# A graph network's dense pass with its stages further apart, and its edge sort in one sweep over tiles of 128 edges

## The chip, the cores and the metric

The kernel runs on one core of a Trainium2 chip. The metric is the device time of one execution in microseconds; of several runs the median is given. A core has five engines that run side by side and meet through semaphores: TensorE (matmuls into PSUM), VectorE, ScalarE, GpSimd (here almost only indirect transfers) and SyncE (which issues plain transfers).

## The reference

50,000 nodes with 128 numbers each, 25,000 edges, sorted by destination in the input. Four graph layers follow each other, each added to its input and normalised over the 128 numbers:

```python
edge_index = jnp.stack([src, dst])
x = _layernorm(x + L0(x, src, dst, edge_attr_4, edge_attr_10, ...))   # tensor-product messages, sum by dst
x = _layernorm(x + L1(x, W, b, src, dst))                             # mean of neighbours, linear, relu
x = _layernorm(x + L2(x, edge_index, W, attn, bias))                  # attention, both directions + loops
x = _layernorm(x + L3(x, node_vec, src, dst, edge_type_64, edge_weight, ...))  # attention over messages
```

A node without edges needs no neighbour: for it each layer is a product with fixed weights. That is what the dense pass computes, for all nodes. For the sums over edges the kernel needs the edges in the order of their destination (25,000 records, `rec_d`), and for layer 2 the 50,000 ends of edges in the order of their node (`rec_c`).

## The kernel before

`build_program` emits the stages one behind the other, with a barrier of all engines between them: the constants (`build_constants`), the dense pass (`build_isolated`, names beginning with iso), the sort (`build_sort`), and the four layers over sorted records, which the change leaves as they are but for two details.

**Loops.** `run_chunks(eng, n, ring, lags, body)` writes each engine's program: step i of an engine handles chunk i - k for each lag k of its list, so stages of different chunks stand in one step. `slot` is the chunk's place in a ring of `ring` buffers. Steps up to two rings are written out, the middle is a loop. There is no scheduler: each engine works in the order in which its `step` is written, and waits on semaphores.

**Constants.** SyncE loads some 60 weight pieces, many with strided rows. TensorE and VectorE combine them after the last has landed.

**Dense pass.** 98 chunks of 512 nodes, four rows of a chunk in each partition. Per chunk: SyncE loads `x_in`; TensorE transposes it (L165, `ps_xT`), ScalarE copies that to `xT` (L584); TensorE multiplies with `WZ` (L531, `ps_z`, 256 columns per 128 nodes); ScalarE sums squares (L565) and makes with Ln and Exp the factors `rstd` (L593 to L596); VectorE scales to `x1` (L623) and `h` (L626), adds them to `y2` (L631) and takes the statistics of the second normalisation; then VectorE's `shift` (L615) and ScalarE's normalised rows into `row2` (L576); TensorE transposes them (L165, `ps_x2T`), ScalarE copies to `x2T` (L590), TensorE multiplies with `W2x` and adds the bias (L646, L647, `ps_w`), ScalarE copies that to `row2` (L653, L654), and SyncE stores `x1` and `row2`. The lags are 0 (T0), 1 (Z1), 2 (X1), 3 (T2) and 4 (W2); `xT`, `x2T` and `y2` have two buffers, `rstd`, `shift` and `mv` one. One Exp per step makes both normalisations' factors. In the same stage GpSimd loads the four words of each edge (destination, source, type, weight), 25 columns at a time with one word per partition and edge, and gathers `node_vec[dst]` into `w_nv` by 200 indirect transfers of 125 rows (L507).

**Sort.** It is a counting sort. A node's number is split into a lane (its low 7 bits) and a quotient (391 values). A tile is `LE` = 125 edges, one per partition; a group is `GT` = 4 tiles. For the histogram VectorE makes two one-hot matrices per tile and key (L885, L886, with 128 and 391 columns) and TensorE multiplies them into PSUM, 400 times (L824). From the prefix sums comes `base`. Then two sweeps of 200 tiles: k = 0 over destinations, k = 1 over sources. Per tile TensorE adds the tile's one-hots to the running table in PSUM (L837, `sort_run`), ScalarE copies the table to `running` (L866), TensorE picks each edge's row of the table with the one-hot of its lane, `oh_row` (L848, fp32; with k = 0 a second one for `base`), and VectorE multiplies the result with the one-hot of the quotient and adds it up, with `rank` (L932, how many equal keys stand earlier in the tile), to the record's place (L945). Once a group VectorE makes `oh_row` from the keys' copy in all partitions (L923, L925) and fills the records (L957 to L969), and GpSimd scatters them: with k = 0 four to `rec_c` and four to `rec_d` (L805, L809), with k = 1 four to `rec_c`. Records and keys have two buffers.

Of the kernel before, what the change touches and what calls it, by code (L numbers as in the profile page):

```python
# [23 lines left out]
W_DST, W_SRC, W_TYPE, W_NV, W_EW, W_SH, W_LEN = 0, 1, 2, 3, 4, 5, 9  # L24
# [160 lines left out]
def build_constants(nc, P, g, A):  # L185
# [27 lines left out]
    with ExitStack() as ctx:  # L213
# [17 lines left out]
            Q.sem(n) for n in ("zeroed", "made", "loaded", "transposed", "turned", "combined", "centred", "flipped"))  # L231
        n_loads = [0]
        zero_first = ("Wsi", "g1", "g2", "o1", "o2", "o3", "fc1", "h1", "h2", "h3")
        with nc.Block() as block:
# [63 lines left out]

            @block.gpsimd
            def _(pool):  # L300
                for n in ("ident", "identb", "heads16", "heads32", "sel_sh", "sel_sh0", "pick16"):
                    nc.gpsimd.memset(w[n][:, :], 1.0)
# [109 lines left out]
def build_isolated(nc, g, w, T, A):  # L412
# [3 lines left out]
    T0, Z1, X1, T2, W2 = range(5)  # L416
    LAGS = [T0, Z1, X1, T2, W2]
    with ExitStack() as ctx:
        P = Phase(nc, ctx, "iso")
        R = 4  # L420
        x_in = P.sb("x_in", [128, R, TPC, D])
        xT, x2T = P.sb("xT", [128, 2, CH]), P.sb("x2T", [128, 2, CH])
# [4 lines left out]
        y2 = P.sb("y2", [128, 2, TPC, D])  # L427
        stats, mv = P.sb("stats", [128, 4, 6]), P.sb("mv", [128, TPC, 2])
        square = P.sb("square", [128, TPC])
        rstd = P.sb("rstd", [128, 2, TPC])  # L430
        shift = P.sb("shift", [128, TPC])
# [6 lines left out]
        ac_ = {k: P.sem("ac_" + k) for k in ("xT", "x2", "x2T", "row", "rstd")}  # L438
        ve_ = {k: P.sem("ve_" + k) for k in ("shift", "x1", "h", "stats")}
        made = P.sem("made")  # L440
        dst_loaded, words_loaded, nv_fetched = P.sem("dst_loaded"), P.sem("words_loaded"), P.sem("nv_fetched")
# [8 lines left out]

        def steps(cs):

            return next(c.i + k + 1 for c, k in zip(cs, LAGS) if c is not None)

        with nc.Block() as block:
            @block.sync
            def _(sp):
# [18 lines left out]
                run_chunks(sp, n, R, [T0, X1 + 2, W2 + 2], step)  # L476
# [4 lines left out]
            @block.gpsimd  # L481
            def _(pool):
                nc.gpsimd.memset(square[:, :], 1.0)
                nc.gpsimd.memset(rstd[:, :, :], 1.0)
                nc.gpsimd.memset(mv[:, :, :], 1.0)
                pool.drain()
                nc.gpsimd.memset(shift[:, :], 0.0).then_inc(made, 1)
                bound = pool.to_reg(N - 1)
                node_vec = A["node_vec"].rearrange("(n a) -> n a", a=1)

                def edges(t):
                    return t.rearrange("(j p) -> p j", p=g.LE)

                GN = 25

                def part(k):
                    return slice(k * GN, (k + 1) * GN)

                with nc.allow_non_contiguous_dma(reason="one word per edge"):
                    pool.dma_start(T.ends[:, 0, part(0)], edges(A["dst"])[:, part(0)]).then_inc(dst_loaded, 16)  # L500
                    for k in range(g.TT // GN):
                        pool.wait_ge(dst_loaded, 16 * (k + 1))
                        hold(pool, w)
                        if k + 1 < g.TT // GN:
                            pool.dma_start(T.ends[:, 0, part(k + 1)], edges(A["dst"])[:, part(k + 1)]).then_inc(dst_loaded, 16)
                        for j in range(k * GN, (k + 1) * GN):
                            pool.indirect_dma_start(T.nv[:, j:j + 1], None, node_vec,  # L507
                                                    bass.IndirectOffsetOnAxis(ap=T.ends[:, 0, j:j + 1], axis=0),
                                                    bounds_check=bound, oob_is_err=False).then_inc(nv_fetched, 16)
                        if k > 0:  # L510
                            pool.wait_ge(words_loaded, 16 * 3 * k)
                            hold(pool, w)
                        for word, name in ((T.ends[:, 1], "src"), (T.kind, "edge_type_64"), (T.ew, "edge_weight")):
                            pool.dma_start(word[:, part(k)], edges(A[name])[:, part(k)]).then_inc(words_loaded, 16)
                pool.wait_ge(nv_fetched, 16 * g.TT)
                pool.wait_ge(words_loaded, 16 * 3 * (g.TT // GN))

            @block.tensor
            def _(pe):
                mm = nc.tensor.matmul  # L520

                def step(cs):
                    t0, z1, _, t2, w2 = cs
                    if z1 is not None:
                        k = z1.slot % 2
# [4 lines left out]
                        for t in range(TPC):  # L530
                            last = mm(pair(ps_z[k])[:, t, :], xT[:, k, t * TILE:(t + 1) * TILE], w["WZ"][:, :],  # L531
                                      start=True, stop=True)
                        last.then_inc(pe_["z"], 1)
                    if w2 is not None:
# [4 lines left out]
                        project(nc, pair(ps_w), x2T[:, w2.slot % 2, :], w).then_inc(pe_["w"], 1)  # L539
                    if t0 is not None:  # L540
                        pe.wait_ge(x_loaded[t0.slot], t0.landed(16))

                        if t0.has(1):
                            pe.wait_ge(ac_["xT"], t0.count(1))
                        transpose4(nc, ps_xT, x_in[:, t0.slot], w["ident"]).then_inc(pe_["xT"], 1)
# [54 lines left out]
            def _(dve):  # L600
# [3 lines left out]
                def step(cs):  # L604
# [31 lines left out]
                    if x1c is not None:  # L636
                        ln_aggregate(nc, stats, mv, TPC)
# [1725 lines left out]
```

## Time and profile before

| | |
|---|---|
| median of 3 runs | 5938.83 us (5925.45 to 5940.6) |
| the profiled execution's own time | 5948.33 us |
| its span | 5946.6 us, 80,546 instructions |
| granted TensorE clock, mean | 0.754 of full speed |
| busy | TensorE 69%, VectorE 67%, ScalarE 45%, GpSimd 66% |

### The profile page before, as it was taken

To read this page: it belongs to the slowest core of one execution; us is meant where nothing else is said; L and a number is where in the kernel's file an instruction comes from. 1 tells how busy PE (TensorE), PEld (TensorE's weight loads), DVE (VectorE), ACT (ScalarE), POOL (GpSimd) and SP (SyncE) were. 2 spreads that over 40 slices of the span, in tenths; PEclk is the share of its full clock that TensorE was granted. 3 is DMA by queue.
4 is the path that set the end of the run, shared out by engine and by line. 5 is a ranking of instruction groups with operands and counts; after the bars stand their busy time and mean duration, and the time that the engine had idled before them with its cause. 6 is when DMAs were issued, how large, how long until landed. Compare 5 with 4: busy or idle time off the path is not lost. (4 is left out here: it accounts for less than half of the span.)

```text
span 5946.6 us, 80546 instructions
## 1 busy us (share of the span) xinstructions
PE 4100.9 (69%) x16666; PEld 2703.1 (45%) x16666; DVE 4008.9 (67%) x14863; ACT 2677.3 (45%) x6837; POOL 3941.7 (66%) x3628
## 2 busy tenths in 40 slices
PE   4777778666666579988687755555555555588886
PEld 2555552222222245544366645555555555344443
DVE  3555549777788768777555537777777777477776
ACT  3666650111122246665455534444444444355554
POOL 3454530677765577777677767777777777477775
PEclk9888879889888779888877765555555555688888
DMA  4666650122221177776433323333333332122221
GB/s 70 137 138 133 136 117 4 23 27 29 28 34 32 30 186 206 190 190 176 112 85 90 92 64 75 75 76 75 76 75 75 75 75 72 36 50 48 49 47 35
DMA packets 882113, 496.91 MB, mean 84 GB/s; under 512 B 569701, under 2 KB 786298, under 8 KB 881870
## 3 DMA queue, kind: packets, MB, share of 16 engines
q1 hardware_dynamic: 747150, 269.45, 19.7%
q0 software_dynamic: 134720, 225.09, 17.0%
q14 instruction: 196, 1.61, 0.1%
q8 instruction: 47, 0.77, 0.1%
HBM read 271.63 MB, written 251.10 MB: 88 GB/s over the span
## 5 line engine op out<-in xcount | busy, mean ns | idle before, releaser
L1067 POOL DMA_INDIRECT x<-l_out,l_to x784 | 796.0, 1015 | 288.9 <-issue 226.2
L1061 POOL DMA_INDIRECT l_xs<-x,l_of x588 | 619.8, 1054 | 271.5 <-issue 172.7
L805 POOL DMA_INDIRECT rec_c<-sort_out_c,sort_at_c x400 | 479.8, 1199 | 404.8 <-issue 288.7
L866 ACT ACTIVATE sort_running<-sort_run 128x391 f32<-128x391 f32 x399 | 198.4, 497 | 807.0 <-PE sort_run L837 807.0
L1777 PE MATMUL l_ps_cols<-l_pick,l_over 128*128 128x4 f32 x784 | 180.8, 301 | 544.6 <-DVE l_y L1946 542.4
L1061 POOL DMA_INDIRECT l_xd<-x,l_of x392 | 420.6, 1073 | 119.5 <-issue 118.0
L1061 POOL DMA_INDIRECT l_other<-row,l_of x392 | 397.3, 1014 | 129.5 <-issue 118.7
L1777 PEld LDWEIGHTS l_ps_cols<-l_pick,l_over 128*128 128x128 f32 x784 | 220.5, 341 | 560.4 <-issue 502.0
L1061 POOL DMA_INDIRECT l_own<-row,l_of x392 | 391.9, 1000 | 119.4 <-issue 119.4
L848 PE MATMUL sort_look<-sort_running,sort_oh_row 128*125 128x391 f32 x800 | 416.7, 609 | 0.0
L837 PE MATMUL sort_run<-sort_oh_quot,sort_oh_lane 125*128 125x391 bf16 x400 | 157.6, 394 | 363.5 <-DVE sort_oh_quot L886 362.2
L1797 PE MATMUL l_ps_step<-l_differ,l_spread_score 128*128 128x128 f32 x784 | 295.7, 481 | 124.1 <-ACT l_spread_score L1821 124.1
L837 PEld LDWEIGHTS sort_run<-sort_oh_quot,sort_oh_lane 125*128 125x128 bf16 x400 | 39.7, 99 | 653.9 <-DVE sort_oh_quot L886 653.7
L507 POOL DMA_INDIRECT w_nv<-node_vec,w_ends x200 | 254.3, 1272 | 60.9 <-issue 60.9
L886 DVE TENSOR_SCALAR sort_oh_quot<-sort_iota_q,sort_quot 125x391 bf16<-125x391 f16 x800 | 286.5, 358 | 0.0
L809 POOL DMA_INDIRECT rec_d<-sort_out_d,sort_at_d x200 | 238.4, 1192 | 60.9 <-issue 52.1
L1797 PEld LDWEIGHTS l_ps_step<-l_differ,l_spread_score 128*128 128x128 f32 x784 | 197.0, 311 | 163.4 <-ACT l_spread_score L1821 163.4
L885 DVE TENSOR_SCALAR sort_oh_lane<-sort_iota_l,sort_lane 125x128 bf16<-125x128 f16 x800 | 224.2, 280 | 69.5 <-issue 66.9
L531 PE MATMUL iso_ps_z<-w_WZ,iso_xT 128*128 128x256 f32 x784 | 266.1, 500 | 2.8 <-ACT iso_xT L584 2.8
L1067 POOL DMA_INDIRECT row<-l_out,l_to x196 | 213.3, 1088 | 68.1 <-issue 56.1
L945 DVE CUSTOM_DVE_ANT_0 sort_junk<-sort_look,sort_oh_quot,sort_rank 125x391 f32<-125x391 f32 x400 | 247.5, 619 | 15.5 <-PE sort_look L848 11.2
L615 DVE SCALAR_TENSOR_TENSOR iso_shift<-iso_mv,iso_rstd 128x4 f32<-128x4 f32 x98 | 15.9, 163 | 350.0 <-ACT iso_rstd L596 350.0
(384 smaller groups left out, 13312.6 us busy)
## 6 DMA issues: line engine op xcount, KB each, us to landing
row<-iso_row SPq DMA_DIRECT2D x98, 544.0 KB, 5.9
l_f_row<-row SPq DMA_DIRECT2D x48, 1024.0 KB
x<-l_f_y SPq DMA_DIRECT2D x96, 512.0 KB, 4.8
iso_x_in<-x SPq DMA_DIRECT2D x98, 256.0 KB
x<-iso_x SPq DMA_DIRECT2D x98, 256.0 KB
x_slot<-l_out SPq DMA_DIRECT2D x49, 256.0 KB, 2.8
x<-l_out,l_to POOLq DMA_INDIRECT x784, 2.3
l_xd<-x_slot SPq DMA_DIRECT2D x49, 256.0 KB
```

Source lines behind the costliest of these rows:

```text
L507: pool.indirect_dma_start(T.nv[:, j:j + 1], None, node_vec, bass.IndirectOffsetOnAxis(ap=T.ends[:, 0, j:j + 1], axis=0), bounds_check=boun ...
L531: last = mm(pair(ps_z[k])[:, t, :], xT[:, k, t * TILE:(t + 1) * TILE], w["WZ"][:, :], start=True, stop=True)
L805: pool.indirect_dma_start(T.rec_c, bass.IndirectOffsetOnAxis(ap=at_c[:, c.slot, t:t + 1], axis=0), out_c[:, c.slot, t, :], None, bounds_ch ...
L809: pool.indirect_dma_start(T.rec_d, bass.IndirectOffsetOnAxis(ap=at_d[:, c.slot, t:t + 1], axis=0), out_d[:, c.slot, t, :], None, bounds_ch ...
L848: ins = nc.tensor.matmul(ps_look[i][c.slot % 2][0:LE, 0:NQ], oh, tab, start=True, stop=True)
L885: v.tensor_scalar(oh_lane[:, s, :], iota_l[0:LE, :], col(lane, c), None, ALU.is_equal)
L886: v.tensor_scalar(oh_quot[:, s, :], iota_q[0:LE, :], col(quot, c), None, ALU.is_equal)\
L945: ins = v.tensor_tensor_reduce(junk[:, i, :], ps_look[i][c.slot % 2][0:LE, 0:NQ], oh_quot[:, c.slot % 4, :], 1.0, first, ALU.mult, ALU.add ...
L1061: pool.indirect_dma_start(out[:, c.slot, t, :], None, table, bass.IndirectOffsetOnAxis(ap=self.of[:, c.slot, which, t:t + 1], axis=0), bou ...
L1067: pool.indirect_dma_start(table, bass.IndirectOffsetOnAxis(ap=self.to[:, c.slot, t:t + 1], axis=0), rows[:, c.slot, t, :], None, bounds_ch ...
L1777: mm(over_rows[:, t, :], over[:, k, ts], pick[:, :], start=True, stop=True)
L1797: mm(ps_step[k][:, ts], spread_score[:, k, t, :], differ[:, :], start=True, stop=False)
```

## The change

The change has three parts, all in the code at once.

1. **The edges' words.** A tile is now 128 edges, and 512 consecutive edges make a group in which partition p holds edges 4p to 4p + 3. The 25,000 edges are padded to 25,088 (196 tiles) with node N. ScalarE's queue loads all words during the constants, four words per piece, and copies the keys to a padded table `keys` in memory. GpSimd only gathers `node_vec`, 196 times 128 rows.
2. **The dense pass.** The lags are 0, 2, 3, 4 (the factors of the second normalisation), 5, 6 (the copy to `x2T`), 7 and 8 (the copy out of `ps_w`). Rings are 8 instead of 4 deep; `xT`, `x2T` and `y2` have four buffers, `rstd1`, `rstd2`, `shift` and `mv` two, `ps_w` one as before. The order within a step differs on TensorE and ScalarE, and each normalisation has an Exp of its own.
3. **The sort.** One sweep handles both keys of a tile: two updates, two copies of tables, three looks. For two of the looks a product with `lift` (2^17 times the identity) raises the wanted element, and ScalarE adds it up with a Relu at bias -2^17; VectorE does the third as before. A group has 12 scatters, three per tile. The records' words lie ready in `words` and are copied at once; the record has the destination twice, so that both kinds of `rec_c` records are cut out of it.

In the layers, the index of the other end is clamped to N - 1 in the instruction that scaled it.

```diff
 @@ build_constants, a new block @@
+            @block.scalar
+            def _(act):
+                act.wait_ge(cleared, 1)
...
+                    for word, name in ((T.ends[:, 0, :], "dst"), (T.ends[:, 1, :], "src"), (T.kind[:, :], "edge_type_64"),
+                                       (T.ew[:, :], "edge_weight")):
+                        act.dma_start(word[:, 0:whole * TPC].rearrange("p (g t) -> p g t", t=TPC),
+                                      A[name][0:whole * CH].rearrange("(g p t) -> p g t", p=128, t=TPC))\
+                           .then_inc(edges_loaded, 16)
...
 @@ build_isolated @@
-    T0, Z1, X1, T2, W2 = range(5)
+    T0, Z1, X1, RT, T2, C2, W2, W3 = 0, 2, 3, 4, 5, 6, 7, 8
-        R = 4
+        R = 8
-        xT, x2T = P.sb("xT", [128, 2, CH]), P.sb("x2T", [128, 2, CH])
+        xT, x2T = P.sb("xT", [128, 4, CH]), P.sb("x2T", [128, 4, CH])
-                run_chunks(pe, n, R, LAGS, step)
+                run_chunks(pe, n, R, [T0, Z1, T2, W2], step)
-                    ac(rstd[:, :, :], rstd[:, :, :], ACT.Exp, scale=-0.5).then_inc(ac_["rstd"], 1)
-                run_chunks(act, n, R, LAGS, step)
+                    if z1 is not None:
+                        ac(rstd1[:, z1.slot % 2, :], rstd1[:, z1.slot % 2, :], ACT.Exp, scale=-0.5).then_inc(ac_["rstd1"], 1)
+                    if rt is not None:
+                        ac(rstd2[:, rt.slot % 2, :], rstd2[:, rt.slot % 2, :], ACT.Exp, scale=-0.5).then_inc(ac_["rstd2"], 1)
+                run_chunks(act, n, R, [T0, Z1, RT, T2, C2, W3], step)
-                run_chunks(dve, n, R, LAGS, step)
+                run_chunks(dve, n, R, [X1, T2], step)
 @@ build_sort, GpSimd @@
-                        pool.indirect_dma_start(T.rec_c, bass.IndirectOffsetOnAxis(ap=at_c[:, c.slot, t:t + 1], axis=0),
...
+                        for i, (table, lo, hi, bound) in enumerate(((T.rec_c, W_DST, W_DST + 2, bound_c),
+                                                                    (T.rec_d, 0, REC, bound_d),
+                                                                    (T.rec_c, W_SRC, W_SRC + 2, bound_c))):
+                            pool.indirect_dma_start(table, bass.IndirectOffsetOnAxis(ap=at[:, c.slot, i, t:t + 1], axis=0),
+                                                    out_d[:, c.slot, t, lo:hi], None, bounds_check=bound, oob_is_err=False)\
 @@ build_sort, TensorE @@
+                    mm(here[0], dst_row, running[:, c.slot % 2, 0, :], start=True, stop=True)
+
+                    mm(here[1], dst_row, base[:, 1, :], start=True, stop=False)
+                    mm(here[1], lift[:, :], oh_quot[:, s, 0, :], start=False, stop=True)
+                    mm(here[2], src_row, running[:, c.slot % 2, 1, :], start=True, stop=False)
+                    mm(here[2], lift[:, :], oh_quot[:, s, 1, :], start=False, stop=True).then_inc(looked, 1)
 @@ build_sort, ScalarE @@
+                        for k in range(2):
+                            last = ac(junk_a[:, k, :], ps_look[1 + k][done.slot % 2][0:LE, 0:NQ], ACT.Relu,
+                                      bias=less[:, 0:1], accum_out=found_a[:, gr.slot, k, t:t + 1])
+                        last.then_inc(summed, 1)
```

How the instructions stand on the engines. In the dense pass, one step of ScalarE in the full pipeline, before (names as above; `junk` and `square` take the squares and their sums):

```order
L565 ACTIVATE iso_junk,iso_square<-iso_ps_z 128x128 x4
L653 ACTIVATE iso_row<-iso_ps_w 128x4x136
L654 ACTIVATE iso_row<-iso_ps_w 128x4x8
L576 ACTIVATE iso_row<-iso_y,iso_shift,iso_rstd 128x128 x4
L584 ACTIVATE iso_xT<-iso_ps_xT 128x512
L590 ACTIVATE iso_x2T<-iso_ps_x2T 128x512
L593 ACTIVATE iso_rstd<-iso_square,w_eps 128x4
L594 ACTIVATE iso_rstd<-iso_mv,w_eps 128x4
L596 ACTIVATE iso_rstd<-iso_rstd 128x8
```

The same step of ScalarE after:

```order
L660 ACTIVATE iso_row<-iso_ps_w 128x4x136
L661 ACTIVATE iso_row<-iso_ps_w 128x4x8
L571 ACTIVATE iso_x2T<-iso_ps_x2T 128x512
L578 ACTIVATE iso_row<-iso_y,iso_shift,iso_rstd 128x128 x4
L586 ACTIVATE iso_xT<-iso_ps_xT 128x512
L590 ACTIVATE iso_junk,iso_square<-iso_ps_z 128x128 x4
L594 ACTIVATE iso_rstd<-iso_square,w_eps 128x4
L597 ACTIVATE iso_rstd<-iso_mv,w_eps 128x4
L600 ACTIVATE iso_rstd<-iso_rstd 128x4
L602 ACTIVATE iso_rstd<-iso_rstd 128x4
```

The squares have moved from the first place to behind the copies, the `x2T` copy from behind the rows to before them (it is now the previous chunk's), and the Exp has become two. In the sweep, one tile of TensorE before (the first sweep; `run` is the table in PSUM, `look` a result of picking from it):

```order
L837 MATMUL sort_run<-sort_oh_quot,sort_oh_lane 128x391
L848 MATMUL sort_look<-sort_running,sort_oh_row 125x391
L848 MATMUL sort_look<-sort_base,sort_oh_row 125x391
L837 MATMUL sort_run<-sort_oh_quot,sort_oh_lane 128x391
L848 MATMUL sort_look<-sort_running,sort_oh_row 125x391
```

and one tile of TensorE after:

```order
L852 MATMUL sort_run<-sort_oh_quot,sort_oh_lane 128x391 x2
L862 MATMUL sort_look<-sort_running,sort_oh_row 128x391
L864 MATMUL sort_look<-sort_base,sort_oh_row 128x391
L865 MATMUL sort_look<-sort_oh_quot,sort_lift 128x391
L866 MATMUL sort_look<-sort_running,sort_oh_row 128x391
L867 MATMUL sort_look<-sort_oh_quot,sort_lift 128x391
```

A tile has seven products instead of three (and two in the second sweep), of which three are fp32 looks. GpSimd's queue in the first sweep has two scatters per tile before:

```order
L805 DMA rec_c<-sort_out_c,sort_at_c 50178x2
L809 DMA rec_d<-sort_out_d,sort_at_d 25090x20
L805 DMA rec_c<-sort_out_c,sort_at_c 50178x2
L809 DMA rec_d<-sort_out_d,sort_at_d 25090x20
L805 DMA rec_c<-sort_out_c,sort_at_c 50178x2
```

and three per tile after, two of them to `rec_c`, of the same record buffer:

```order
L818 DMA rec_c<-sort_out_d,sort_at 50178x2
L818 DMA rec_d<-sort_out_d,sort_at 25090x20
L818 DMA rec_c<-sort_out_d,sort_at 50178x2 x2
L818 DMA rec_d<-sort_out_d,sort_at 25090x20
L818 DMA rec_c<-sort_out_d,sort_at 50178x2
```

The second sweep, with its 200 scatters, is gone.

## Rows read from the trace of the kernel before

**Rows 1.** Windows by stage: us; busy PE, PEld, DVE, ACT, POOL; clock, DMA share, GB/s.

```profile
73.00:886.00 813.00, 627.80 (x2744) 461.28 (x2744) 411.65 (x1764) 509.37 (x1876) 375.59 (x237) 0.84 0.62 133
886.00:1055.00 169.00, 136.74 (x402) 38.78 (x402) 164.71 (x813) 1.15 (x1) 2.24 (x12) 0.95 0.04 4
1055.00:1657.00 602.00, 383.27 (x1002) 170.99 (x1002) 470.53 (x2150) 99.98 (x201) 464.34 (x389) 0.90 0.23 28
1657.00:2078.00 421.00, 262.49 (x600) 102.22 (x600) 343.84 (x1453) 98.95 (x199) 253.84 (x212) 0.80 0.18 31
```

**Rows 2.** Timeline of a dense step: start us, us, engine, line, operation.

```profile
499.68 0.66 PE L165 MATMUL iso_ps_xT<-w_ident,iso_x_in 128*128 128x128 f32 x4
...
499.78 0.62 ACT L653 ACTIVATE iso_row<-iso_ps_w 128x544 f32<-128x544 f32 x1 [1.06 <-PE iso_ps_w L647]
...
500.38 1.64 ACT L576 ACTIVATE iso_row<-iso_y,iso_shift,iso_rstd 128x128 f32<-128x128 f32 x4
...
502.07 0.66 PE L165 MATMUL iso_ps_x2T<-w_ident,iso_row 128*128 128x128 f32 x4 [1.74 <-ACT iso_row L576]
...
502.57 1.98 PE L531 MATMUL iso_ps_z<-w_WZ,iso_xT 128*128 128x256 f32 x8
...
504.39 0.41 PE L646 MATMUL iso_ps_w<-w_W2x,iso_x2T 128*128 128x144 f32 x2
...
506.68 0.66 PE L165 MATMUL iso_ps_xT<-w_ident,iso_x_in 128*128 128x128 f32 x4
...
509.64 3.30 PE L531 MATMUL iso_ps_z<-w_WZ,iso_xT 128*128 128x256 f32 x8
```

**Rows 3.** Timeline of the first sweep, over the end of a group.

```profile
1303.19 0.34 PE L837 MATMUL sort_run<-sort_oh_quot,sort_oh_lane 125*128 125x391 bf16 x1 [0.32 <-DVE sort_oh_quot L886]
...
1303.37 0.82 PE L848 MATMUL sort_look<-sort_running,sort_oh_row 128*125 128x391 f32 x2
...
1304.03 0.82 PE L848 MATMUL sort_look<-sort_base,sort_oh_row 128*125 128x391 f32 x2
1304.34 1.19 POOL L809 DMA_INDIRECT rec_d<-sort_out_d,sort_at_d  x1 [0.30 <-issue]
...
1306.10 0.42 DVE L923 TENSOR_SCALAR sort_lane_row<-sort_key_row 128x500 int32<-128x500 int32 x1 [1.67 <-DMA sort_key_row<-dst]
...
1307.19 0.23 DVE L885 TENSOR_SCALAR sort_oh_lane<-sort_iota_l,sort_lane 125x128 bf16<-125x128 f16 x1
```

**Rows 4.** Timeline of the constants: SyncE's queue, TensorE's first transpose.

```profile
8.70 5.68 SPq L249 DMA_DIRECT2D w_h<-L_gnn_W_fc  x3
...
54.15 0.45 PE L329 MATMUL prep_pt<-w_ident,prep_l1w 128*128 128x128 f32 x1 [54.15 <-DMA prep_tcn<-L_gnn_time_coeff]
```

**Rows 5.** Timeline of the histogram.

```profile
949.85 5.46 PE L824 MATMUL sort_look<-sort_oh_quot,sort_oh_lane 125*128 125x391 bf16 x14
949.88 0.31 DVE L886 TENSOR_SCALAR sort_oh_quot<-sort_iota_q,sort_quot 125x391 bf16<-125x391 f16 x1
```

**Rows 6.** Groups on GpSimd by form (busy us, mean ns), one tile (min/median/max).

```profile
L1067 POOL DMA_INDIRECT x<-l_out,l_to x784 | 796.0, 1015 | 288.9 <-issue 226.2 <-ACT l_out L1474 30.3 <-ACT l_out L1848 22.9
...
L805 POOL DMA_INDIRECT rec_c<-sort_out_c,sort_at_c x400 | 479.8, 1199 | 404.8 <-issue 288.7 <-DVEq L970 116.1
...
L507 POOL DMA_INDIRECT w_nv<-node_vec,w_ends x200 | 254.3, 1272 | 60.9 <-issue 60.9
L809 POOL DMA_INDIRECT rec_d<-sort_out_d,sort_at_d x200 | 238.4, 1192 | 60.9 <-issue 52.1 <-DVEq L970 8.8
...
L1061 POOL DMA_INDIRECT l_own<-row,l_of x392: 995/999/1012, 3521.9 to 5031.3; - x196
```

**Rows 7.** Timeline of both sweeps: a look at the low level, two tiles.

```profile
1058.01 1.51 PE L848 MATMUL sort_look<-sort_running,sort_oh_row 128*125 128x391 f32 x2
...
1807.40 0.25 DVE L885 TENSOR_SCALAR sort_oh_lane<-sort_iota_l,sort_lane 125x128 bf16<-125x128 f16 x1 [0.35 <-issue]
...
1808.90 0.33 DVE L885 TENSOR_SCALAR sort_oh_lane<-sort_iota_l,sort_lane 125x128 bf16<-125x128 f16 x1 [0.20 <-issue]
```

More of the change, by code:

```diff
@@ L482, in _ @@
             def _(pool):
[L483 to L487, printed above, removed]
                 bound = pool.to_reg(N - 1)
                 node_vec = A["node_vec"].rearrange("(n a) -> n a", a=1)
[L491 to L514, printed above, removed]
+                for j in range(g.TT):
+                    pool.indirect_dma_start(T.nv[:, j:j + 1], None, node_vec,
+                                            bass.IndirectOffsetOnAxis(ap=T.ends[:, 0, j:j + 1], axis=0),
+                                            bounds_check=bound, oob_is_err=False).then_inc(nv_fetched, 16)
                 pool.wait_ge(nv_fetched, 16 * g.TT)
-                pool.wait_ge(words_loaded, 16 * 3 * (g.TT // GN))
             @block.tensor
@@ L522, in step @@
                 def step(cs):
-                    t0, z1, _, t2, w2 = cs
+                    t0, z1, t2, w2 = cs
+                    if t0 is not None:
+                        pe.wait_ge(x_loaded[t0.slot], t0.landed(16))
+                        if t0.has(1):
+                            pe.wait_ge(ac_["xT"], t0.count(1))
+                        transpose4(nc, ps_xT, x_in[:, t0.slot], w["ident"]).then_inc(pe_["xT"], 1)
                     if z1 is not None:
-                        k = z1.slot % 2
                         pe.wait_ge(ac_["xT"], z1.count())
@@ L538, in step @@
                             pe.wait_ge(ac_["row"], w2.count(1))
[L539 to L545, printed above, removed]
+                        project(nc, pair(ps_w), x2T[:, w2.slot % 4, :], w).then_inc(pe_["w"], 1)
                     if t2 is not None:
@@ L601, in _ @@
                 v = nc.vector
[L602 removed]
                 def step(cs):
[L605 to L606 removed]
+                    x1c, t2 = cs
                     dve.drain()
[L609 to L610 removed]
                     if t2 is not None:
[L613 to L615 removed]
+                        dve.wait_ge(ac_["rstd2"], t2.count())
+                        if t2.has(2):
+                            dve.wait_ge(ac_["x2"], t2.count(2))
+                        k = t2.slot % 2
+                        v.scalar_tensor_tensor(shift[:, k, :], mv[:, k, :, 0], -1.0, rstd2[:, k, :], ALU.mult, ALU.mult)\
                          .then_inc(ve_["shift"], 1)
@@ L753, in step @@
                     c = cs[0]
-                    k = step.k
-                    first = c.i - k * (TT // GT)
-                    if not isinstance(first, int):
-                        first = sp.snap(first)
-                    start = first * GE if isinstance(first, int) else sp.snap(first * GE)
+                    start = c.i * GE
+                    last = isinstance(start, int) and start + GE > g.E
+                    if not isinstance(start, int):
+                        start = sp.snap(start)
@@ L773, in _ @@
-                for step.k in range(2):
-                    run_chunks(sp, TT // GT, 2, [0], step, base=step.k * (TT // GT))
+                    hold(sp, w)
+                    for k in range(2):
+                        sp.dma_start(key_row[:, c.slot, k, :], edges(T.keys[k]).partition_broadcast(128))\
+                          .then_inc(keys_landed[c.slot], 16)
+                    if c.slot_used():
+                        sp.wait_ge(scattered[c.slot], c.landed(16 * 3 * GT, 1))
+                    hold(sp, w)
```

458 lines of the change are left out of this document (238 added, 220 removed).

## The prediction

> **What bounds the kernel now.** I read the windows by stage first, because the page's shares average over stages with different limits [rows 1]. The change touches the constants (before 73 us), the dense pass over the nodes (73 to 886), the histogram of the sort (886 to 1055) and its two sweeps (1055 to 1657, 1657 to 2078). The reader is to see that in the dense pass no engine is busy over 77%, at a granted clock of 0.84, and that GpSimd is busy 464 of 602 us in the first sweep but 254 of 421 in the second.
>
> Then the timeline of one dense step, from one group of TensorE's `xT` transposes to the next, 499.68 to 506.68: 7.0 us [rows 2]. It is a ring through two engines. The `w` products (504.39) release the row copy on ScalarE (499.78 one step earlier), behind it ScalarE makes the normalised rows (500.38), for which TensorE has sat idle 1.74 us when it transposes them (502.07); the copy of that transpose must be there before the next `w`, and `z` (502.57) fills only the middle. In the next step `z` takes 3.30 us (509.64) instead of 1.98: that is the 1.2 GHz level of the clock against the 2.4 GHz one. The mean step is 813 / 98 = 8.3 us. So two costs lie above the engines' work: the ring's idle time, and the stretches at the low level that follow steps in which TensorE waited.
>
> Then the sort. In the first sweep a scatter on GpSimd takes 1.19 us after 0.30 of issue [rows 3]; 400 of them at 1.49 to 1.50 make 600 us, the whole window. VectorE even waits there for keys, 1.67 us before a group [rows 3]. In the second sweep 200 scatters are 300 us and the window is 421: the chain of one-hots, TensorE and VectorE sets the time, 2.1 us per tile.
>
> **The constants.** Eleven loads go on ScalarE's queue beside SyncE's loads, the last of which TensorE's first transpose waits for at 54.15 [rows 4]. Three SyncE loads of 3,200 four-byte runs take 5.68 us, 1.9 each [rows 4]. The four big new loads have 6,144 runs of 16 bytes each: at the same price per run 3.6 us, 15 in all. Bounds: 0, as there are 50 us to hide them in, and 15 if they delay every other load. I take 4 us, nearer to the lower, since the two queues issue side by side.
>
> **The dense pass.** Nothing of the engines' work goes but the one-word loads; the Exp is split in two. ScalarE is busy 509 / 98 = 5.2 us a step [rows 1], with the second Exp 5.3. TensorE at the high level: 0.5 + 0.5 for the transposes (502.07 to 502.57), `z` 1.82 (to 504.39), `w` 2.29 (to 506.68): 5.1 us. VectorE 412 / 98 = 4.2, with its drains below 5. With the new distances every product that an engine consumes was made a step earlier, except two: ScalarE's rows feed TensorE's transposes in the same step, and the single buffer of `w` must be copied out before the next `w`. Behind `w` (2.3) come the transposes and `z` (2.8), during which the copy (0.62) fits. So the two engines are level, and TensorE's busy share goes from 77% to about 90%, which should keep it at the high level most of the time (the nearest row is the histogram's, 81% busy and a granted clock of 0.95 [rows 1]). Bounds for a step: 5.2 (no wait left) and 7.0 (today's step at the high level). I take 5.8, near the engines' sum, with a tenth for handovers and short falls of the clock. The pipeline is eight deep instead of four: 106 steps, 90 full ones (522 us) and 16 partial ones at half of today's mean, 4 us (64), and 6 for the first load and the last stores: 592 us instead of 813, **-221** (bounds -275 and -113). The DMA engines have room: share 0.62 today [rows 1], with the one-word loads in it. GpSimd's 196 gathers of `nv` need 196 x 1.3 = 255 us and stay hidden.
>
> **The histogram.** 392 pairs of one-hots instead of 400, at 5.46 / 14 = 0.39 us [rows 5]: -3; six copies into `words`: +2. **-1**.
>
> **The merged sweep.** 196 tiles with three scatters each: 588 against 600 now. Transfers of 125 rows cost 1.19 to 1.27 us on GpSimd; those of 128 rows 1.015 in the mean of the largest group and 0.999 in the median of one that nothing disturbs [rows 6]. Bytes don't explain it: of the 125-row ones, 8 bytes a row cost as much as 80 (1.199 and 1.192). The bounds are 1.00 and 1.19; I take 1.015 + 0.30 of issue, 15.8 us for the 12 of a group, 49 groups.
>
> The Trainium skill, "DMA: Bandwidth & Descriptors", section "Why a DMA increments its semaphore by 16 and not by 1", states that a DMA uses the largest number of engines up to 16 that divides its slowest dimension: 5 for 125 rows, 16 for 128. By that rule the row count is what differs, and the sum is the one with 1.015; with 1.19 the scatters alone would be 588 x 1.49 = 876 us, 82 more than the 794 below. The trace shows the two prices, not the engines.
>
> The other side of the race is the tile chain. TensorE now: an update 0.18 (1303.19 to 1303.37), a look 0.66 (1303.37 to 1304.03) [rows 3]. After: two updates, three looks in fp32 and two bf16 products of the update's shape: 4 x 0.18 + 3 x 0.66 = 2.7 us at the high level, some 5.2 at the low one, where a look takes 1.51 instead of 0.82 [rows 3, 7]. At the first sweep's 0.90 that is 3.0. ScalarE beside it: two copies and two sums of 391 columns, each under 0.6 (0.62 for 544 columns [rows 2]), 2.4 us. VectorE: a tile took 1.50 us in the second sweep (1807.40 to 1808.90 [rows 7]); a pair of one-hots (0.39) and a ranking (an estimate of 0.3: the 1.50 less the pair leave 1.1 for ranking, lookup and drain) more is 2.2, and 2.6 with an allowance for GpSimd's traffic. Once a group come the row one-hots, twice as wide (1.09 now, 1306.10 to 1307.19 [rows 3], so 2.0), and at its end the wait for ScalarE's sums (1.0) and the records (0.9). Group: 4 x 3.0 + 3.9 = 15.9 us, level with GpSimd's 15.8. Two record buffers decouple them, so I take 16.2: 794 us. Before it 18 us to the first record, after it 6 for the last landing and the barrier: 818 us instead of 1,023 (602 + 421 [rows 1]), **-205** (bounds: -235 with scatters at 1.00 and no wait, -123 with scatters at 1.19).
>
> SyncE's order: it issues a group's attributes only when the scatters two groups back have landed, and the next group's keys behind them. VectorE's wait of 1.67 us is that order; with 16 us a group instead of 12 it is covered.
>
> **Later stages** keep their instructions; only padding slots point to another row: 0.
>
> **Sum** against the profiled execution (span 5946.6, time 5948.3): +4 - 221 - 1 - 205 = -423, 5525. The median of the runs shown is 9.5 us lower, 5938.8, so **5516 us**.
>
> **The rivals.**
> 1. Scatters of small rows cost 1.19 with 128 rows as well: 876 + 24 = 900, 82 more: 5598. For it: no row shows a 128-row transfer of few bytes. Against: 8 and 80 bytes cost the same.
> 2. The dense step stays at 7.0, because the clock keeps falling or the `w` buffer closes the ring again: 90 x 1.2 = 108 more: 5624. For it: the clock falls today in a pass that is 77% busy.
> 3. The tile chain falls behind GpSimd: at the second sweep's 0.80 [rows 1] 3.4 a tile, with 1 us of VectorE's delays 18.4 a group, 49 x 2.2 = 108 more: 5624.
> 4. VectorE holds GpSimd up. If each of the 588 scatters waited for one one-hot of 0.31 [rows 5], 182 more: 5698. Against: in the first sweep, with two one-hots for two scatters, their mean is 1.20 at most, and the median of the quiet group is only as much lower as its 128 rows explain [rows 6]. The Trainium skill, "SBUF — State Buffer", section "Who interferes with whom", states that a two-port VectorE instruction and GpSimd exclude each other for a whole instruction; four one-hots for three scatters speak for it.
> 5. Slower than before: TensorE is at 1.2 GHz all through the sweep and ScalarE's sums no longer overlap. A tile is then 5.2 + 1.4 = 6.6, a group 30.3, the sweep 1,509: 6207. It ends above today's time once a tile takes 5.2 us (a group 24.8). Against: granted clocks of 0.90 and 0.80 with TensorE only 64 and 62% busy [rows 1].
>
> **The chances.** Forecast 0.60 (its own range 5455 to 5575), rival 1 0.12, rival 2 0.10, rival 3 0.10, rival 4 0.03, rival 5 0.05. The range 5445 to 5640 takes in the forecast's bounds and rivals 1 to 3 and leaves out 4, 5 and the tails. 0.3% (18 us) is about what a measurement of this kernel tells from no change. All cases but the fifth are faster, and a part of that one ends level: 0.95, 0.01, 0.04.
>
> **What the profile after would show.** Dense steps 5.8 us apart, a granted clock above 0.93 there, ScalarE over 85% busy, the pass over by about 669 us. Scatters of 1.00 to 1.03 us in the sweep, twelve in 16.2 us, GpSimd rarely waiting for VectorE. TensorE's first transpose at 55 to 62 us. I am wrong if the dense steps stay near 7, if a scatter shows 1.19, or if GpSimd waits more than 1 us in each group.

## The result, and the profile after

| | before | after |
|---|---|---|
| median of 4 runs, us | 5939.1 (5925.5 to 5940.6) | 5457.2 (5445.5 to 5460.3) |
| profiled span, us | 5946.6 | 5457.5 |

The ratio is 0.9186, 95% interval 0.9166 to 0.9205: 482 us less, where 423 were forecast. The time lies inside the range, near its low end, and 59 us below the forecast. The windows by stage, in the columns of [rows 1], say where:

```profile
0.00:84.00 84.00, 4.03 (x13) 2.51 (x13) 15.55 (x62) 0.00 (x0) 5.45 (x28) 1.00 0.57 18
84.00:614.00 530.00, 510.98 (x2744) 381.81 (x2744) 417.56 (x1764) 486.36 (x1961) 198.54 (x196) 0.98 0.58 201
614.00:783.00 169.00, 102.15 (x395) 23.16 (x396) 163.64 (x804) 1.28 (x1) 2.76 (x15) 0.95 0.03 7
783.00:1592.00 809.00, 610.41 (x1966) 412.25 (x1964) 539.88 (x2254) 397.52 (x1177) 600.38 (x588) 0.91 0.17 36
1592.00:5457.00 3865.00, 2705.78 (x11905) 1937.57 (x11905) 2615.95 (x8624) 1965.23 (x4560) 2831.51 (x2757) 0.69 0.37 93
...
130.00:560.00 430.00, 429.68 (x2369) 322.77 (x2368) 361.22 (x1522) 416.94 (x1691) 163.81 (x163) 1.00 0.62 213
```

| stage | before | after | change | forecast |
|---|---|---|---|---|
| constants | 73 | 84 | +11 | +4 |
| dense pass | 813 | 530 | -283 | -221 |
| histogram | 169 | 169 | 0 | -1 |
| sweep | 1,023 | 809 | -214 | -205 |
| later stages | 3,869 | 3,865 | -4 | 0 |

Now one dense step, answering to [rows 2]. From one group of `x2T` transposes to the next it takes 5.06 us (5.05 in the median over the pass; every eighth step is 0.3 longer). No TensorE matmul row carries an idle time; the last window above shows the engine busy 430 of 430 us at the 2.4 GHz level, and ScalarE 417.

```profile
300.62 0.66 PE L165 MATMUL iso_ps_x2T<-w_ident,iso_row 128*128 128x128 f32 x4
...
301.12 0.60 PE L165 MATMUL iso_ps_xT<-w_ident,iso_x_in 128*128 128x128 f32 x4
...
301.55 1.89 PE L539 MATMUL iso_ps_z<-w_WZ,iso_xT 128*128 128x256 f32 x8
...
301.71 0.30 ACT L594 ACTIVATE iso_rstd<-iso_square,w_eps 128x4 f32<-128x4 f32 x1
301.91 0.28 ACT L597 ACTIVATE iso_rstd<-iso_mv,w_eps 128x4 f32<-128x4 f32 x1
302.26 0.20 ACT L600 ACTIVATE iso_rstd<-iso_rstd 128x4 f32<-128x4 f32 x1
302.37 0.19 ACT L602 ACTIVATE iso_rstd<-iso_rstd 128x4 f32<-128x4 f32 x1
302.47 0.60 ACT L660 ACTIVATE iso_row<-iso_ps_w 128x544 f32<-128x544 f32 x1
302.59 0.16 DVE L618 SCALAR_TENSOR_TENSOR iso_shift<-iso_mv,iso_rstd 128x4 f32<-128x4 f32 x1 [0.51 <-ACT iso_rstd L602]
...
305.68 0.55 PE L165 MATMUL iso_ps_x2T<-w_ident,iso_row 128*128 128x128 f32 x3
```

The constants, against [rows 4]: SyncE's first load of `w_h` takes 10.25 us instead of 5.68, the one behind it 5.37, and TensorE begins 11.2 us later. ScalarE's queue (ACTq) is busy at the same time.

```profile
11.55 10.25 SPq L251 DMA_DIRECT2D w_h<-L_gnn_W_fc  x3
21.84 5.37 SPq L251 DMA_DIRECT2D w_Wsi<-L_gnn_W_si_1o  x1
31.47 5.68 SPq L251 DMA_DIRECT2D w_h<-L_gnn_W_fc  x3
...
2.11 0.46 ACTq L310 DMA_DIRECT2D w_ends<-dst  x1
2.61 4.18 ACTq L315 DMA_DIRECT2D w_ends<-dst  x1
...
65.35 0.45 PE L364 MATMUL prep_pt<-w_ident,prep_l1w 128*128 128x128 f32 x1 [65.35 <-DMA prep_tcn<-L_gnn_time_coeff]
```

And the sweep: GpSimd's groups from 790 to 1600 us (busy, mean ns, idle before), against [rows 6], then what GpSimd and VectorE waited for (us in total, times, longest).

```profile
L818 POOL DMA_INDIRECT rec_c<-sort_out_d,sort_at x392 | 406.8, 1038 | 304.7 <-DVEq L1002 185.6 <-issue 119.1
L818 POOL DMA_INDIRECT rec_d<-sort_out_d,sort_at x196 | 193.6, 988 | 59.7 <-issue 55.5 <-DVEq L1002 4.3
```

```profile
POOL rec_c L818 <- DVEq L1002: 185.6, 1, 185.6
...
POOL rec_d L818 <- DVEq L1002: 4.3, 14, 0.3
...
DVE sort_lane_row L962 <- DMA sort_key_row<-keys: 104.1, 46, 3.3
DVE sort_at L997 <- ACT sort_junk_a L898: 78.4, 49, 1.9
```

The 588 scatters take 1.02 us in the mean, 0.98 in the median, and 0.30 of issue. GpSimd waits for VectorE once, before the first group (185.6 us, from the end of GpSimd's own preparations for the sort at 617.5), and 4.3 us in all after that. The mean lies above the median mostly because of 67 scatters of 1.26 us (their median), as a rule the seventh of a group. 65 of them run beside one of the two instructions of 1,024 columns by which VectorE makes the row one-hots once a group:

```profile
1208.53 0.75 DVE L968 TENSOR_SCALAR sort_oh_row<-sort_lane_row,sort_iota_p 128x1024 f32<-128x1024 int32 x1
1208.87 1.26 POOL L818 DMA_INDIRECT rec_c<-sort_out_d,sort_at  x1 [0.30 <-issue]
```

All time above 0.98 us a scatter adds up to 23 us of the sweep.

### The profile page after: what moved, and what is told of

Read it like the earlier page. It is cut to its first block and busy times, and to the rows that moved or that the text cites. A ratio compares the mean times of both kernels' runs of the same rounds, so it can differ in the third digit from the quotient of the medians.

```text
span 5457.5 us, 78065 instructions
## 1 busy us (share of the span) xinstructions
PE 3933.3 (72%) x17022; PEld 2757.3 (51%) x17022; DVE 3752.6 (69%) x13507; ACT 2850.4 (52%) x7699; POOL 3638.6 (67%) x3584
## 5 line engine op out<-in xcount | busy, mean ns | idle before, releaser
L818 POOL DMA_INDIRECT rec_c<-sort_out_d,sort_at x392 | 406.8, 1038 | 304.7 <-DVEq L1002 185.6
L928 DVE TENSOR_SCALAR sort_oh_quot<-sort_iota_q,sort_quot 128x391 bf16<-128x391 f16 x784 | 297.6, 407 | 0.1
L516 POOL DMA_INDIRECT w_nv<-node_vec,w_ends x196 | 198.5, 1013 | 142.1 <-issue 142.1
L927 DVE TENSOR_SCALAR sort_oh_lane<-sort_iota_l,sort_lane 128x128 bf16<-128x128 f16 x784 | 244.2, 320 | 36.2 <-issue 34.7
L1496 ACT ACTIVATE l_out<-l_y,l_shift,l_rstd 128x128 f32<-128x128 f32 x588 | 241.0, 481 | 19.4 <-issue 14.8
L818 POOL DMA_INDIRECT rec_d<-sort_out_d,sort_at x196 | 193.6, 988 | 59.7 <-issue 55.5
L125 DVE BATCH_NORM_STATS2 l_stats<-l_y 128x6 f32<-128x128 f32 x980 | 214.8, 281 | 21.4
L898 ACT ACTIVATE sort_junk_a<-sort_look,sort_less 128x391 f32<-128x391 f32 x392 | 227.5, 595 | 1.9 <-PE sort_look L867 1.9
L1099 DVE TENSOR_TENSOR_SCAN l_drop<-l_zeros,l_drop,l_ps_step 128x512 f32<-128x512 f32 x145 | 184.9, 1275 | 60.1 <-PE l_ps_step L2071 59.9
L852 PE MATMUL sort_run<-sort_oh_quot,sort_oh_lane 128*128 128x391 bf16 x392 | 106.2, 355 | 164.5 <-DVE sort_oh_quot L928 162.9
```

Source lines behind the costliest of these rows:

```text
L125: nc.vector.bn_stats(stats[:, at + t, :], y[:, t, :])
L516: pool.indirect_dma_start(T.nv[:, j:j + 1], None, node_vec, bass.IndirectOffsetOnAxis(ap=T.ends[:, 0, j:j + 1], axis=0), bounds_check=boun ...
L818: pool.indirect_dma_start(table, bass.IndirectOffsetOnAxis(ap=at[:, c.slot, i, t:t + 1], axis=0), out_d[:, c.slot, t, lo:hi], None, bounds ...
L898: last = ac(junk_a[:, k, :], ps_look[1 + k][done.slot % 2][0:LE, 0:NQ], ACT.Relu, bias=less[:, 0:1], accum_out=found_a[:, gr.slot, k, t:t ...
L927: v.tensor_scalar(oh_lane[:, s, k, :], iota_l[0:LE, :], cols(lane[:, k, :], c), None, ALU.is_equal)
L928: last = v.tensor_scalar(oh_quot[:, s, k, :], iota_q[0:LE, :], cols(quot[:, k, :], c), None, ALU.is_equal)
```

## The experiments

The kernel after is the base of all. Stages are compared from TensorE's first `xT` transpose to its last `w` product (522 us for the base) and from the first copy of the running table to the last scatter (795), because what follows the last scatter varies by 28 us between executions with the same instructions (3848 to 3876).

**1. The dense pass as before.**

```diff
-    T0, Z1, X1, RT, T2, C2, W2, W3 = 0, 2, 3, 4, 5, 6, 7, 8
+    T0, Z1, X1, T2, W2 = range(5)
-        R = 8
+        R = 4
```
(with the old orders on the three engines, the old small buffers and one Exp again; GpSimd only gathers.)

> The changed kernel with one part undone: the dense pass has its old lags (0 to 4), rings and orders of ScalarE, VectorE and TensorE again; word loads in the constants, gathers of 128 rows and the merged sweep stay as changed. If the parts simply add, the dense stage is back at 813 us with steps 7.0 us apart and a granted clock near 0.84, no other stage moves by over 5 us, and the whole takes 5457 + 283 = 5740 us (5725 to 5755). Rival: part of the dense gain came from GpSimd, which no longer issues word loads and whose gathers are shorter; then the stage ends below 780 us and the whole below 5710.

Measured: 5734.6 us (5710.9 to 5739.0), the stage 804 us, sweep 794.

```profile
87.00:890.00 803.00, 625.24 (x2742) 459.28 (x2740) 411.80 (x1764) 505.82 (x1869) 195.85 (x195) 0.84 0.38 131
```

The parts add: 282 us, the whole dense gain, hang on the lags, rings, buffers and orders, none on the word loads (before, the stage took 805). The "7.0 apart" in my expectation was a slip: 7.0 is a step at the high level; steps of 7.0 mix with some of about 8 and some of 9.1 to 9.7, 8.1 in the mean.

**2. Close lags, deep rings.** As 1, with `R = 8`.

> As the run before (old lags and orders), but with rings of 8 for x_in, x1 and row2. Lags theory: a step is set by the loops that close within it (ScalarE normalises x2, waits for TensorE's transposes of it, copies them, then waits for VectorE's statistics of the same step), which deeper rings don't touch: steps stay 7.0 us apart, whole 5740 us. Buffer theory: loads and stores held the engines, so deeper rings give most of the gain: steps below 6 us, whole below 5650.

Measured: 5732.6 us, the stage 800. TensorE still sits idle in every step for the rows that ScalarE makes in that step, as in [rows 2]:

```profile
502.30 1.11 PE L165 MATMUL iso_ps_x2T<-w_ident,iso_row 128*128 128x128 f32 x4 [1.74 <-ACT iso_row L590]
```

**3. Far lags, shallow rings.**

```diff
-        R = 8
+        R = 4
```

> The changed kernel with its far lags, but rings of 4 instead of 8 for x_in, x1 and row2. Lags theory: the store of a row2 slot leaves at the eighth step after its chunk was loaded and the slot is written again in the ninth, about 5 us later against 2 to 3 us for the transfer, so rings of 4 do nearly as well: steps 5.05 to 5.3 us, whole 5457 to 5480. Buffer theory: steps above 6 us, whole above 5540.

Measured: 5442.6 us; the stage 524, step 5.05. `R` buys nothing in either kernel. What does it is the far lags together with what came with them: the buffers of `xT`, `x2T`, `y2` and the small tiles, and the orders on TensorE and ScalarE. The argument for the lags is the wait in [rows 2], which is gone; no run changes the lags without the orders, so their shares are not shown.

**4. No bias product.** The second table's rows lack their bias.

```diff
-        last = nc.tensor.matmul(out[:, t, ROW2_P:ROW2_X], w["ones3"][:, :], w["bias2"][:, 0:D], ...)
```

> The changed kernel without the four bias products per dense step (TensorE's 0.23 us each; the rows of the second table lack their bias). TensorE is busy 430 of 430 us of full steps and ScalarE 417, so if TensorE sets the step, it shrinks from 5.05 us until ScalarE stops it at 417 / 430 x 5.05 = 4.9 us: 90 steps x 0.15 = 14 us less, the dense stage 516 instead of 530. If ScalarE sets the step already and TensorE's records only look full, the step stays 5.05. If TensorE's lower load makes the clock fall, the step grows beyond 5.05 and the granted clock of the stage goes below 0.98.

Measured: 5442.7 us, the stage 513, but the full steps stay at 5.05. TensorE's busy time falls from 430 to 347 us of the same 430, and ScalarE is what it waits for, twice a step:

```profile
130.00:560.00 430.00, 346.99 (x2034) 278.11 (x2032) 361.19 (x1522) 416.90 (x1692) 165.02 (x163) 1.00 0.62 213
...
300.66 0.66 PE L165 MATMUL iso_ps_x2T<-w_ident,iso_row 128*128 128x128 f32 x4 [0.70 <-ACT iso_row L578]
303.79 1.22 PE L653 MATMUL iso_ps_w<-w_W2x,iso_x2T 128*128 128x144 f32 x8 [0.26 <-ACT iso_row L660]
```

So a TensorE that shows 430 of 430 did not set the step; my first expectation of 4.9 fell. The granted clock stays at the 2.4 GHz level with these two short waits, where the one of 1.74 us before went with a mean of 0.84. The 9 us gained lie at the end of the pass: the copies to `x2T` end 3 us earlier, and the time from the last of them to the last `w` product goes from 8.7 to 3.3 us.

**5. Shorter squares.** The variance is taken over 32 of the 128 columns alone.

```diff
-ac(junk[:, t, :], pair(...)[:, t, 0:D], ACT.Square, ...)
+ac(junk[:, t, 0:32], pair(...)[:, t, 0:32], ACT.Square, ...)
```

> The changed kernel with ScalarE's four squares per dense step over 32 of the 128 columns (the variance is then taken over these 32 alone), which takes some 0.1 us off each, 0.3 to 0.4 us of ScalarE's 4.9 a step. If TensorE sets the step, nothing moves: 5.05 us, the stage 530. If ScalarE sets it, the step shrinks by the 0.3 to 0.4 us or until TensorE's own sum stops it, and the stage ends 10 to 35 us earlier.

Measured: 5435.3 us, the stage 505 (-17), steps 4.95: only 0.10 of what ScalarE was spared (0.3) comes out. What stops the step there is read in 6.

**6. One Ln and one Exp.** The variances of both layers lie side by side in `mv`, so that ScalarE roots both at once.

```diff
-    ac(rstd1[...], square[:, :], ACT.Ln, ...)
-    ac(rstd2[...], mv[..., 1], ACT.Ln, ...)
+    ac(rstd[:, k, :, lo:hi], mv[:, k, :, 1 + lo:1 + hi], ACT.Ln, ...)
```
(and one Exp instead of two.)

> The changed kernel with ScalarE's two Ln and two Exp of a dense step made one each over both layers' variances, which lie side by side; nothing is left out. Start to start one Ln is 0.20 us and one Exp 0.11 of ScalarE's 5.05. If ScalarE sets the step by its own work and TensorE's sum is next at 4.95 (the step of the short squares), steps go to 4.95 and the dense stage is 10 to 17 us shorter, the whole about 5443. If TensorE sets the step, nothing moves. What could go wrong: the one Ln waits for both VectorE's statistics and ScalarE's own squares; a step above 5.05 would show that the statistics come late.

Measured: 5429.4 us (5419.7 to 5431.2), ratio to before 0.9135 (0.9118 to 0.9153); steps 4.95, the stage 506 (-16). Together 4 to 6 place both limits: ScalarE at 5.05, TensorE at 4.95. The first full steps show the two paces apart: ScalarE's copies to `x2T` come 4.77 us apart for six steps (4.73 in 5), until, as I read it, the buffers between the engines are used up. TensorE's `z` come 4.95 apart, then and later.

```profile
87.00:593.00 506.00, 496.38 (x2744) 386.92 (x2744) 412.66 (x1764) 464.97 (x1766) 198.71 (x195) 0.99 0.60 208
...
123.34 1.89 PE L538 MATMUL iso_ps_z<-w_WZ,iso_xT 128*128 128x256 f32 x8
124.54 0.60 ACT L570 ACTIVATE iso_x2T<-iso_ps_x2T 128x512 f32<-128x512 f32 x1
128.29 1.89 PE L538 MATMUL iso_ps_z<-w_WZ,iso_xT 128*128 128x256 f32 x8
129.31 0.60 ACT L570 ACTIVATE iso_x2T<-iso_ps_x2T 128x512 f32<-128x512 f32 x1
```

**7. Two more scatters a group.**

```diff
+if t % 2 == 1:
+    r = 128 if t == 1 else 125
+    pool.indirect_dma_start(T.spare, ...(ap=at[0:r, c.slot, 0, t:t + 1], axis=0), out_d[0:r, c.slot, t, 0:2], ...)
```

> The changed kernel with 14 scatters per group of four tiles instead of 12: two more of 8-byte rows into a table that nothing reads, one of 128 rows and one of 125. If GpSimd's issue sets the pace of the sweep, the scatter of 128 rows costs 0.98 + 0.30 us as its neighbours and that of 125 rows 1.19 + 0.30, so the sweep grows by 49 x 2.77 = 136 us, from 795 to 930, and the whole from 5457 to 5593. If another engine's chain through a group sets the pace and GpSimd only follows it, the added issues fill its idle time and the sweep grows by less than 40 us. If the row count has no part in the price, the scatter of 125 rows shows 0.98 us in the same groups and the sweep grows by 125 us.

Measured: 5585.5 us, the sweep 928 (+133 of the 136). After the first group GpSimd waits 4.6 us in all for records, and VectorE's wait for keys takes up the rest, 218.6 us instead of 104.1. GpSimd sets the sweep.

The extra scatter of 125 rows (the 14th of a group) takes 1.20 us in the median. That of 128 rows (the seventh) did not cost 0.98, as I expected, but 1.26, because it now stands beside VectorE's row one-hots, and the twelve others are shorter for it (0.99 in the mean instead of 1.02). In the last two groups VectorE has no row one-hots left to make: there 128 rows cost 0.98 and 125 rows 1.20. The rows show the 128-row one beside the row one-hots, then one of 128 and one of 125 rows from these last groups:

```profile
1203.09 1.18 POOL L823 DMA_INDIRECT spare<-sort_out_d,sort_at  x1 [0.30 <-issue]
...
1706.65 0.98 POOL L823 DMA_INDIRECT spare<-sort_out_d,sort_at  x1 [0.30 <-issue]
...
1715.66 1.20 POOL L823 DMA_INDIRECT spare<-sort_out_d,sort_at  x1 [0.30 <-issue]
...
DVE sort_lane_row L967 <- DMA sort_key_row<-keys: 218.6, 46, 6.2
```

**8. Gathers of seven row counts.** The rows left out keep a zero.

```diff
+r = (128, 127, 125, 120, 112, 96, 64)[j % 7]
-pool.indirect_dma_start(T.nv[:, j:j + 1], ...)
+pool.indirect_dma_start(T.nv[0:r, j:j + 1], ...)
```

> The changed kernel, but the 196 gathers of the node words cover 128, 127, 125, 120, 112, 96 and 64 of their 128 rows in turn (the words of the rows left out stay zero). They lie beside the dense pass and 198 of its 530 us, so the whole stays within 0.3% of 5457 us. Price of one by rows, if the number of engines that share the rows sets it (largest divisor up to 16: 16, 1, 5, 15, 16, 16, 16): 0.99 us for 128, 112, 96 and 64, about that for 120, 1.25 for 125 and the most, above 1.25, for 127. Rival A, any count that isn't a multiple of 16 takes a slower path: 1.25 alike for 127, 125 and 120. Rival B, the price goes with the number of rows: 125 lies below 128, 64 far below.

Measured: 5443.8 us; medians of 28 each: 1.02, **2.61** (127 rows), 1.27 (125), 1.09 (120), 1.00, 0.98 and 0.95. Eight in a row, beginning and ending with 127 rows:

```profile
97.65 2.61 POOL L517 DMA_INDIRECT w_nv<-node_vec,w_ends  x1 [0.30 <-issue]
100.57 1.27 POOL L517 DMA_INDIRECT w_nv<-node_vec,w_ends  x1 [0.31 <-issue]
102.14 1.09 POOL L517 DMA_INDIRECT w_nv<-node_vec,w_ends  x1 [0.30 <-issue]
103.53 1.00 POOL L517 DMA_INDIRECT w_nv<-node_vec,w_ends  x1 [0.30 <-issue]
104.84 0.98 POOL L517 DMA_INDIRECT w_nv<-node_vec,w_ends  x1 [0.30 <-issue]
106.13 0.95 POOL L517 DMA_INDIRECT w_nv<-node_vec,w_ends  x1 [0.30 <-issue]
107.39 1.02 POOL L517 DMA_INDIRECT w_nv<-node_vec,w_ends  x1 [0.31 <-issue]
108.71 2.66 POOL L517 DMA_INDIRECT w_nv<-node_vec,w_ends  x1 [0.30 <-issue]
```

Both rivals fall: 127, 125 and 120 differ, and 64 rows save 7%. The prices fall in the order of the largest divisor up to 16 (1, 5, 15, 16). The Trainium skill, "DMA: Bandwidth & Descriptors", section "Why a DMA increments its semaphore by 16 and not by 1", states that a DMA takes the largest number of engines up to 16 that divides its slowest dimension. The trace agrees in the order of the prices; it doesn't show the engines.

**9. Keys first.** SyncE asks for a group's keys before it waits for old scatters (attributes one group later).

> The changed kernel with SyncE's order in the sweep altered: the keys of the next group are asked for before SyncE waits for the scatters of an old group (attributes go one group later). VectorE now waits 104 us of the sweep for keys, 46 times up to some 2.5 us. If GpSimd's issue alone sets the pace, that waiting only moves elsewhere: last scatter within 3 us of 795 us after the sweep's start, whole 5457 within 0.3%. If VectorE's wait for the keys is part of a chain that holds GpSimd's records back, the sweep ends 10 to 50 us earlier.

Measured: 5452.1 us (5451.6 to 5455.3), the sweep 794. VectorE no longer waits for keys, but 111.3 us for attributes: slack moved, nothing gained. The row one-hots now come at other places in the group, and the long scatters go with them: 47 of 49 seventh scatters were above 1.1 us before, 1 is now, and the long ones stand mostly at the first, eleventh and twelfth place.

```profile
DVE sort_at L1005 <- DMA sort_out_d<-edge_attr: 111.3, 35, 7.1
```

**10. Words late.**

```diff
+if name == "src":
+    act.wait_ge(loaded, 16 * n_loads[0])
```
(and the wait for these loads at the end of the dense pass.)

> The changed kernel, but ScalarE issues only the dst words at the start; the words of src, kind and weight and the keys are issued when all of SyncE's loads have landed, and are waited for at the end of the dense pass. If the 11 us that the constants grew by come from small-run transfers of two queues delaying each other, TensorE's first transpose comes back from 65.3 us to 55 to 58 and the whole is 8 to 10 us shorter, 5447 to 5450. Rival: they come from something else in the constants, such as GpSimd's clearing of the word tables or the dst words alone; then the first transpose stays above 62 us and the whole within 4 us of 5457. What could take the gain back: the late loads run beside the first dense steps and stretch them.

Measured: 5449.3 us (5430.9 to 5449.9); first transpose at 55.1, dense stage 522 as before. The totals overlap with the base's (5445.5 to 5460.3), so the gain is read from the stage.

```profile
9.99 5.62 SPq L252 DMA_DIRECT2D w_h<-L_gnn_W_fc  x3
15.66 2.40 SPq L252 DMA_DIRECT2D w_Wsi<-L_gnn_W_si_1o  x1
...
2.62 4.07 ACTq L320 DMA_DIRECT2D w_ends<-dst  x1
...
55.10 0.45 PE L372 MATMUL prep_pt<-w_ident,prep_l1w 128*128 128x128 f32 x1 [55.10 <-DMA prep_tcn<-L_gnn_time_coeff]
```

With ScalarE's queue quiet, `w_h` takes 5.6 us again: 10 of the 11 us were the two queues' loads delaying each other. ScalarE's side was delayed too: behind the long loads, the short ones of `edge_type` and `edge_weight` take 3.5 and 3.8 us now, and took 7.0 and 6.1 beside `w_h`. That short runs are the reason was not tried. The `dst` words, still at the start, cost at most the 1 us that is left (55.10 against 54.15).

**11. One root and split tail.** The four loads of the last 106 rows as 96 rows and 10.

```diff
+for lo, hi in ((0, even), (even, lanes)):
+    act.dma_start(word[lo:hi, ...], ...)
```

> The version with one root, words at the start as in the changed kernel, but each of the four loads of the last 424 words, which cover 106 rows of four words and hold ScalarE's queue for 4.2 to 7.0 us, is split into 96 rows and 10 rows. The gathers of other row counts paid 2.61 us for 127 rows, 1.27 for 125, 1.09 for 120 and 0.95 to 1.02 for 128, 112, 96 and 64; by the divisor rule 106 rows go to two engines, 96 to sixteen and 10 to ten. If that is what holds the queue, the pieces take 0.4 to 0.9 us each, ScalarE's queue is done before 14 us instead of 28.5, SyncE's first load of the second radial layer takes under 8 us instead of 10.25, the first transpose comes at 55 to 60 us instead of 65 and the whole is 5 to 10 us below the one root's 5429. Rival: short runs of four words are slow by themselves; then the two pieces together take 4 us or more, and the first transpose stays above 63 us and the whole at 5429.

Measured: 5436.3 us (5432.6 to 5446.9), first transpose at 64.8: the theory falls. The two pieces of `dst` take 4.7 us in all: 4.03 for the 96 rows, 0.6 for the 10.

```profile
2.11 0.45 ACTq L310 DMA_DIRECT2D w_ends<-dst  x1
2.61 4.68 ACTq L319 DMA_DIRECT2D w_ends<-dst  x2
```

The rival's signs came (4.7 us for the two pieces, 64.8, a total within 0.2% of 5429), but its reason, that such runs are slow by themselves, doesn't fit the load in front, whose 6,144 runs of the same length show 0.45. What is slow is the load right behind that one, here of 96 runs. That it waits until the queue has room would fit; it was not tried alone and stays open.

**12. One root and late words.** 6 and 10 together.

> The one root and the late words together, a version meant to beat both kernels with nothing left out. They act in different stages, so they should add: first transpose at 55 us (-10), dense steps 4.95 (-10 to -17), whole 5457 - 24 = 5433 us (5425 to 5442). If the late words' transfers disturb the first dense steps more when these are shorter, less than 15 us is left of it.

Measured: 5420.4 us (5414.1 to 5435.0), ratio to before 0.9130 (0.9111 to 0.9149), below the range I gave. The first transpose comes at 56.0 and the dense stage takes 508 us. This version is below both kernels, by 0.7% under the one after. Against 6 alone (5429.4) the intervals overlap; the 9 us between them are shown by the stages, not by the totals.

## Why the prediction was right, and where its sizes were off

- **Dense pass, -221 against -283.** The step is the term that was mis-sized: "I take 5.8, near the engines' sum, with a tenth for handovers and short falls of the clock". Measured 5.05, below my lower bound of 5.2 as well, so that -283 lies outside the stage's own bounds (-275 to -113): 90 x 0.75 = 68 us, where 62 are missing (the longer eighth steps and the partial ones took some back). The tenth wasn't there. With no wait in the step the clock never fell (1.00 from 130 to 560 us), and the bound had counted ScalarE's busy time as the old rows had it, 509 us of 98 steps, to which another Exp was added; it came to 486. The mechanism held (1 to 3): with the loop open the idle time and the low level are both gone, though the lags' share in that is not split from the orders'. ScalarE at 92% of the stage and a clock of 0.98 are within what I named.
- **Merged sweep, -205 against -214.** Scatters cost 1.02 in the mean, as taken (1.015), and twelve take 15.9 us where I took 16.2. That the mean fits is partly luck: it is 0.98 plus the row one-hots' share, a term that I had not split off. The tile chain, which I put level with GpSimd at 15.9, is shorter: VectorE waits 104 us for keys, so an estimate of what a group of its own needs is at most (794 - 104) / 49 = 14.1. I had written that with 16 us a group the wait for keys is covered. It isn't: it comes in 46 groups, up to 3.3 us. It costs nothing, because it is slack, which grew in 7 when GpSimd got more work, and moved to another wait in 9 without a gain. Rivals 1 and 3 fall: 128 rows cost 0.98 and GpSimd waited 4.3 us. Rival 4 happened in small: VectorE's row one-hots lengthen about one scatter a group by 0.28, 23 us at most against the 182 that I priced; the one-hots of the tiles, which I had named, add nothing that the median shows.
- **Constants, +4 against +11.** Inside the bounds (0, 15), but I chose the wrong end, and the first transpose came at 65.35, outside the 55 to 62 that I named: "the two queues issue side by side" left out that each slows the other's loads (10).
- **Histogram and later stages**: -1 and 0, measured 0 and -4, the latter within their own spread.
- **Rival 2** (step of 7.0) and **rival 5** (low level in the sweep) did not happen: the sweep's clock was 0.91, a tile 2.78 us on TensorE.

The sum was off by 66 us on the profiled execution: 62 in the dense step, 9 in the sweep, 4 later, less 7 in the constants and 1 in the histogram; the windows are rounded to a microsecond, which leaves the 1 over.

## What to carry to other kernels

When a pipelined step has a loop that closes within it, move the consumer a step away rather than only adding buffers; then expect the engines' own sums with no allowance, and work on the engine that the lightened one turns out to wait for. A busy share of 100% does not say which engine that is: take work off one and see whether the step moves. Cut tiles so that indirect transfers have 128, 112, 96 or 64 rows, and try to keep loads of thousands of runs away from another queue's loads that something waits for.

## What the runs showed of the hardware that I had not expected

An indirect transfer of 127 rows holds GpSimd for 2.61 us and one of 128 for 1.02 (8). A row one-hot of 1,024 columns on VectorE lengthens the scatter that runs beside it from 0.98 to 1.26 us, and moving it moves the long scatter (7, 9). Loads on a second queue slow a group of three from 5.6 to 10.3 us (10). A load of 6,144 runs shows 0.45 us on its queue, and the next load, of 96 or 106 runs, 3.5 to 7.0 (10, 11).
